# The context's layer norm moved to cross attention and its key and value projection to the routing stage

## The diff under test

The cross attention pipeline now also loads each context tile, computes its mean and variance on VectorE, normalises it on GpSimd and stores it to DRAM. The routing stage loads the normalised tiles, turns them on TensorE, applies gain and shift on ScalarE, projects them to 512 columns, copies them and stores them to a second DRAM tensor: tile 0, and the turning of tile 1, ahead of the gating, the rest behind it. The perceiver loads these keys and values instead of making them. The projection's weights are loaded at the start of cross attention instead of in windowed attention. The core of the diff:

```diff
--- before.py
+++ after.py
...
+    k.cn_dram = nc.dram_tensor("context_normalised", (B, P, C), F32).ap()
+    k.pair_dram = nc.dram_tensor("context_keys_values", (B, P, 2 * D), F32).ap()
...
+                    sp.wait_ge(cn_ready, n - 1)
+                    sp.dma_start(token[:, s, :], k.ctx_tok[bass.ds(n, 1)].rearrange("a s c -> (a s) c")).then_inc(
+                        token_loaded[s], 16)
...
+                if st.has(1):
+                    n, s = st.n(1), st.slot(1)
+                    sp.wait_ge(cn_ready, n + 1)
+                    sp.dma_start(k.cn_dram[bass.ds(n, 1)].rearrange("a s c -> (a s) c"), cn[:, s, :]).then_inc(
+                        cn_kept[s], 16)
...
-                    inverse_root(k, pool, rstd[:], mv[:, 1:2], rstd_steps, n)
+                    kinds = 2 if cross else 1
+                    inverse_root(k, pool, rstd[:, 0:kinds], mv[:, 0:kinds, 1], rstd_steps, n)
+                    if cross:
+                        pool.wait_ge(rstd_steps, 2 * n + 2)
+                        after(pool, cn_kept[n % 2], 16 * (n // 2))
+                        nc.gpsimd.tensor_scalar(cn[:, n % 2, :], token[:, n % 2, :], mv[:, 1, 0:1], rstd[:, 1:2],
+                                                ALU.subtract, ALU.mult).then_inc(cn_ready, 1)
 ...
-                    nc.vector.bn_stats(stats[:], row(k.x, n)).then_inc(ln, 1)
+                    t = nc.vector.bn_stats(stats[:, 0, :], row(k.x, n))
+                    if cross:
+                        dve.wait_ge(token_loaded[s], 16 * (st.use(0) + 1))
+                        t = nc.vector.bn_stats(stats[:, 1, :], token[:, s, :])
+                    t.then_inc(ln, 1)
                     after(dve, xn_ready, n)
+                    if cross:
+                        after(dve, cn_ready, n)
                     hold(dve, ln, n + 1)
-                    nc.vector.bn_aggr(mv[:], stats[:]).then_inc(mv_ready, 1)
+                    t = nc.vector.bn_aggr(mv[:, 0, :], stats[:, 0, :])
+                    if cross:
+                        t = nc.vector.bn_aggr(mv[:, 1, :], stats[:, 1, :])
+                    t.then_inc(mv_ready, 1)
...
+        p_ct = ctx.enter_context(nc.psum_tensor("r_p_ct", [P, 512], F32))
+        p_pair = [ctx.enter_context(nc.psum_tensor(f"r_p_pair{i}", [P, 512], F32)) for i in range(2)]
+        c_t, pair = sb("c_t", [P, 2, KD, P]), sb("pair", [P, 2, 2 * D])
+        cn, cn_loaded = sb("cn", [P, 2, C]), [sem("cn0"), sem("cn1")]
+        ct_ready, ct_copied, pair_ready, pair_copied = (
+            sem("ct_ready"), sem("ct_copied"), sem("pair_ready"), sem("pair_copied"))
+        kept = [sem("kept0"), sem("kept1")]
...
+        @block.sync
+        def _(sp):
+            for b in range(2):
+                sp.dma_start(cn[:, b, :], k.cn_dram[b]).then_inc(cn_loaded[b], 16)
+            for b in range(N):
+                if 1 <= b < N - 1:
+                    sp.wait_ge(ct_ready, b)
+                    sp.dma_start(cn[:, (b + 1) % 2, :], k.cn_dram[b + 1]).then_inc(cn_loaded[(b + 1) % 2], 16)
+                sp.wait_ge(pair_copied, b + 1)
+                sp.dma_start(k.pair_dram[b], pair[:, b % 2, :]).then_inc(kept[b % 2], 16)
+            sp.wait_ge(kept[0], 16 * (N // 2))
+            sp.wait_ge(kept[1], 16 * (N // 2))
...
+            def context_copied(b):
+                act.wait_ge(ct_ready, b + 1)
+                after(act, pair_ready, b - 1)
+                for i, rows in enumerate((P, C - P)):
+                    t = nc.scalar.activation(c_t[0:rows, b % 2, i, :], p_ct[0:rows, i * P:(i + 1) * P], ACT.Identity,
+                                             bias=k.col("xb", i, rows), scale=k.col("xg", i, rows))
+                t.then_inc(ct_copied, 1)
+
+            def projected_copied(b):
+                act.wait_ge(pair_ready, b + 1)
+                after(act, kept[b % 2], 16 * (b // 2))
+                nc.scalar.copy(pair[:, b % 2, :], p_pair[b % 2][:]).then_inc(pair_copied, 1)
+
+            context_copied(0)
+            context_copied(1)
+            projected_copied(0)
             for n in range(N):
                 act.wait_ge(t_ready, n + 1)
                 after(act, logits_ready, n - 1)
                 nc.scalar.copy(xn_t[:, n % 2, :], p_t[n % 2][:, 0:D]).then_inc(t_copied, 1)
+            for b in range(2, N):
+                context_copied(b)
+                projected_copied(b - 1)
+            projected_copied(N - 1)
...
+            def context_turned(b):
+                after(pe, ct_copied, b)
+                pe.wait_ge(cn_loaded[b % 2], 16 * (b // 2 + 1))
+                nc.tensor.transpose(p_ct[:, 0:P], cn[:, b % 2, 0:P], k.const("ident"))
+                nc.tensor.transpose(p_ct[0:C - P, P:2 * P], cn[:, b % 2, P:C], k.const("ident")).then_inc(ct_ready, 1)
+
+            def context_projected(b):
+                pe.wait_ge(ct_copied, b + 1)
+                after(pe, pair_copied, b - 1)
+                for i, rows in enumerate((P, C - P)):
+                    t = nc.tensor.matmul(p_pair[b % 2][:], c_t[0:rows, b % 2, i, :], k.wc[0:rows, i, :], start=i == 0,
+                                         stop=i == KD - 1)
+                t.then_inc(pair_ready, 1)
+
+            pe.wait_ge(k.loaded["wc"], 32)
+            context_turned(0)
+            context_turned(1)
+            context_projected(0)
             for n in range(N + 1):
                 if n < N:
                     turned(n)
...
             ranked(N // G - 1)
+            for b in range(2, N):
+                context_turned(b)
+                context_projected(b - 1)
+            context_projected(N - 1)
...
-                if not isinstance(st.pair, int) or 1 <= st.step < N:
-                    n, s = st.n(-1), st.slot(-1)
-                    sp.wait_ge(cn_ready, n - 1)
-                    sp.dma_start(token[:, s, :], k.ctx_tok[bass.ds(n, 1)].rearrange("a s c -> (a s) c")).then_inc(
-                        token_loaded[s], 16)
+                if st.has(0) and (not isinstance(st.pair, int) or st.pair > 0):
+                    n, s = st.n(0), st.slot(0)
+                    sp.wait_ge(qk_ready, n - 1)
+                    sp.dma_start(pair[:, s, :], k.pair_dram[bass.ds(n, 1)].rearrange("a p d -> (a p) d")).then_inc(
+                        pair_loaded[s], 16)
...
-                if st.has(0):
-                    n, s = st.n(0), st.slot(0)
-                    after(pool, in_ready, n)
-                    hold(pool, rstd_ready, st.step + 1)
-                    nc.gpsimd.tensor_scalar(cn[:], token[:, s, :], mv[:, 2, 0:1], rstd[:, 2:3], ALU.subtract,
-                                            ALU.mult).then_inc(cn_ready, 1)
...
-                    for i, src in enumerate((p_c, p_l)):
+                    for i, src in enumerate((pair[:, s], p_l)):
...
-                    act.wait_ge(proj_ready, 3 * n + 2)
                     after(act, ss_ready, n)
+                    act.wait_ge(pair_loaded[st.slot(1)], 16 * (st.use(1) + 1))
+                    square_of(2, pair[:, st.slot(1)])
+                    act.wait_ge(proj_ready, 2 * n + 2)
                     square_of(0, p_q)
                     square_of(1, p_l)
-                    act.wait_ge(proj_ready, 3 * n + 3)
-                    square_of(2, p_c)
                 if st.has(6):
...
-                    nc.tensor.transpose(p_in[:, P:2 * P], xn[:, P:D], ident)
-                    nc.tensor.transpose(p_in[:, 2 * P:3 * P], cn[:, 0:P], ident)
-                    nc.tensor.transpose(p_in[0:C1, 3 * P:4 * P], cn[:, P:C], ident).then_inc(in_ready, 1)
+                    nc.tensor.transpose(p_in[:, P:2 * P], xn[:, P:D], ident).then_inc(in_ready, 1)
...
-                if st.has(1):
-                    n = st.n(1)
-                    pe.wait_ge(in_copied, 2 * n + 2)
-                    project(p_c[:], 2, wc)
```

More of the change, by code:

```diff
@@ L219, in decoder @@
         k.loaded = {n: ctx.enter_context(nc.semaphore(n + "_loaded")) for n in (
-            "consts", "bias", "ffn", "wa0", "wa1", "wp", "ws", "fill", "wg")}
+            "consts", "bias", "ffn", "wa0", "wa1", "wp", "ws", "fill", "wg", "wc")}
         def const(name, table=CONSTS, t=k.sb_c):
@@ L236, in decoder @@
             linear_attention(k, x_seq, cols, bias, expert_bias, consts, consts16)
+            k.wc = first.enter_context(nc.sbuf_tensor("wc", [P, KD, 2 * D], F32))
             softmax_attention(k, 0)
@@ L239, in decoder @@
             experts(k)
-        k.wq, k.wl, k.wc, k.wo = (sb("p_wq", [P, KD, D]), sb("p_wl", [P, KD, 2 * D]), sb("p_wc", [P, KD, 2 * D]),
-                                  sb("p_wo", [P, KD, D]))
+        k.wq, k.wl, k.wo = sb("p_wq", [P, KD, D]), sb("p_wl", [P, KD, 2 * D]), sb("p_wo", [P, KD, D])
         k.wr, k.down, k.up = sb("s_wr", [P, KD, E]), sb("s_down", [P, E, KD * F1 + 1]), sb("s_up", [P, E, D])
@@ L642, in softmax_attention @@
         if cross:
-            ctx_t = sb("ctx_t", [P, 2, KD, P])
+            ctx_t, token = sb("ctx_t", [P, 2, KD, P]), sb("token", [P, 2, C])
```

(78 more changed lines are left out.)

## The computation

```python
    x = x + _L0_attn_ref(...)
    x = x + _L0_xattn_ref(_layernorm(x), ctx_768, ...)           # cross attention
    x = x + _L0_ffn_ref(_layernorm(x), ...)                      # routing and experts
    x = x + _L1_attn_ref(_layernorm(x), ...)
    x = x + _L1_xattn_ref(ctx_768, _layernorm(x), mask, ...)     # perceiver
    x = x + _L1_ffn_ref(_layernorm(x), ...)

def _L1_xattn_ref(x, latents, mask, ...):                        # here x is the context
    xn = layernorm(x, ln_x_g, ln_x_b)
    ln = layernorm(latents, ln_l_g, ln_l_b)
    q = ln @ Wq.T
    kv = jnp.concatenate([xn @ Wkv.T, ln @ Wlkv.T], axis=1)
    k, v = (kv[..., :INNER], kv[..., INNER:])
    qn = rmsnorm(q, qn_g) * SCALE
    kn = rmsnorm(k, kn_g)
    ...
```

## The kernel as it stood

| what | before |
|---|---|
| median of 3 runs | 1005.37 us (1003.69 to 1006.86) |
| the profiled execution | 1011.5 us, its span 1009.8 us |
| TensorE busy | 867.0 us (86%) |
| VectorE busy | 594.8 us (59%) |
| ScalarE busy | 381.5 us (38%) |
| GpSimd busy | 308.0 us (31%) |
| granted TensorE clock, whole span | 0.918 of full |
| routing: first statistics to last scatter | 346.50 to 384.73 us |
| first load of the experts' stage | 389.47 us |
| perceiver: first context statistics | 764.4 us |

### One profiled run, no edit

How to read it: one execution, slowest core, us unless ns; L and a number is a source line. 1 busy time by engine, 2 the same in 40 slices (tenths; PEclk the granted TensorE clock), 3 DMA queues, 4 the chain that set the end, 5 groups by cost and what they waited for, 6 DMA issues and landing times. The chain is left out here.

```text
span 1009.8 us, 23025 instructions
## 1 busy us (share of the span) xinstructions
PE 867.0 (86%) x7603; PEld 651.7 (65%) x7604; DVE 594.8 (59%) x1498; ACT 381.5 (38%) x1108; POOL 308.0 (31%) x463
## 2 busy tenths in 40 slices
PE   3888886699999584999999499999984799999985
PEld 1444443588888474999999377777862456666663
DVE  2688887456666453343433168778762467777762
ACT  1343443144444210212122024343431367776752
POOL 2455544433110151000000252323103354544321
PEclk9899998599999856999999789999996799999996
DMA  6796121797211011111102410000000000000000
GB/s 202 263 384 241 63 69 53 246 343 275 66 43 38 1 53 53 38 36 36 36 34 70 133 36 12 17 12 10 1 2 16 9 9 9 19 19 18 14 14 31
DMA packets 48426, 76.38 MB, mean 76 GB/s; under 512 B 5796, under 2 KB 34628, under 8 KB 48232
## 3 DMA queue, kind: packets, MB, share of 16 engines
q1 hardware_dynamic: 33224, 41.64, 12.5%
q0 software_dynamic: 6992, 23.99, 6.8%
q10 hardware_dynamic: 8144, 9.89, 2.9%
HBM read 43.11 MB, written 32.39 MB: 75 GB/s over the span
## 5 line engine op out<-in xcount | busy, mean ns | idle before, releaser
L785 ACT ACTIVATE a_prob<-a_p_s 128x512 f32<-128x512 f32 x128 | 70.3, 612 | 53.8 <-PE a_p_s L1052 53.8
L1419 PEld LDWEIGHTS e_p_h<-e_xs_t,e_w_now 128*128 128x128 f32 x736 | 88.0, 196 | 2.0 <-issue 0.9
L856 DVE TENSOR_REDUCE a_smax<-a_p_s 128x4 f32<-128x512 f32 x128 | 79.5, 683 | 16.1 <-PE a_p_s L977 15.8
L1419 PE MATMUL e_p_h<-e_xs_t,e_w_now 128*128 128x128 f32 x736 | 88.2, 279 | 0.5 <-issue 0.5
L1405 PE MATMUL e_p_y<-w,e_hidden_t 128*128 x368 | 83.2, 379 | 0.0
L1405 PEld LDWEIGHTS e_p_y<-w,e_hidden_t 128*128 128x128 f32 x368 | 68.1, 190 | 8.6
L1357 DVE TENSOR_SCALAR e_hidden_t<-e_p_h,e_b_now 128x128 f32<-128x128 f32 x92 | 25.9, 343 | 75.2 <-PE e_p_h L1419 75.2
L1341 ACT ACTIVATE e_hidden_t<-e_p_h,e_b_now 128x128 f32<-128x128 f32 x92 | 26.3, 368 | 112.3 <-PE e_p_h L1419 112.3
L559 PE MATMUL l_p_q<-l_wq,l_xn_t 128*128 128x512 f32 x128 | 66.1, 643 | 0.0
L1323 POOL DMA_DIRECT2D experts_output<-e_y x23 | 12.5, 544 | 168.6 <-DVE e_y L1375 168.6
L171 POOL TENSOR_SCALAR a_rstd<-a_mv 128x1 f32<-128x1 f32 x32 | 6.1, 190 | 168.3 <-DVE a_mv L879 168.2
(11 more groups left out here) (279 smaller groups left out, 2086.7 us busy)
## 6 DMA issues: line engine op xcount, KB each, us to landing
w<-in_w_w SPq DMA_DIRECT2D x16, 1024.0 KB, 13.6
tokens_by_expert<-a_zero POOLq DMA_DIRECT2D x16, 1024.0 KB, 9.7
context_values<-l_values ACTq DMA_DIRECT2D x16, 256.0 KB, 2.2
a_v<-context_values SPq DMA_DIRECT2D x16, 256.0 KB, 2.7
e_xs<-tokens_by_expert SPq DMA_DIRECT2D x23, 128.0 KB, 2.0
experts_output<-e_y POOLq DMA_DIRECT2D x23, 128.0 KB, 2.0
x<-in_x_seq SPq DMA_DIRECT2D x4, 512.0 KB, 5.8
context_turned<-l_ctx_t ACTq DMA_DIRECT2D x16, 128.0 KB, 1.9
```

The lines of the kernel that those rows point to most:

```text
L785: nc.scalar.activation(prob[:, i, :], p_s[i][:], ACT.Exp).then_inc(exp_ready, 1)
L856: nc.vector.tensor_reduce(smax[:, i, 0:4], halves(p_s[i][:]), AX.X, ALU.max).then_inc(max_ready, 1)
L1419: t = nc.tensor.matmul(o, w1_now[:, s, i, j * P:(j + 1) * P], xs_t[:, i, :], start=i == 0, stop=i == KD - 1)
```

## Measured

Run time went up by 9.6%.

The kernel takes 1104.09 us (median of 4 runs, 1101.61 to 1108.10) against 1006.12 us before (1003.69 to 1011.21): 1.0957 times as long, with a 95% interval of 1.0918 to 1.0996. That is 98 us slower. The profiled execution took 1103.32 us with a span of 1101.7 us.

A forecast was written before the change was run, and what follows sets the result against it. TensorE was taken to bound the perceiver, and a serial load-to-copy chain at half clock the routing after the last gate. 1005 + 90 routing + 2 cross attention - 27 perceiver = 1070 us, 8 in 10 between 1040 and 1086.

The forecast's parts named there:

- the tail of the routing: Routing stage after the last gate: load, turning, projection and copy of each context run serially, stage ending 95 us later.
- The rival: Routing stage: loads run ahead of copies, about 2 us a tile, routing grows 20 us, kernel 1000 us; faster given 0.04.
- The half clock there: Routing stage after the last gate: clock 0.50, so a context's four matmuls cost about 3.7 us, twice 1.88.
- some rise: Routing stage: clock mostly low but rising somewhat, so 90 us is counted; at the full clock it would be 63 us.
- The length of a turn: Routing stage, per context: load 1.9, transposes 0.67, matmuls 3.7, copy 0.55, issue and semaphores 0.4; given as 7.3 us, thirteen times.
- The context work ahead of the gating: Routing stage's prologue: context work fits in the wait for the first statistics, about 1 us late.
- 2 us in all: Cross attention: 0.5 us of VectorE and 1 us of GpSimd work more per tile, off TensorE's path; 2 us longer.
- 27 us as kept: Perceiver: 2.1 us of TensorE work leaves each of 16 tiles, 34 us; other chains become limits, so 27 us is gained.

## Review

### Why the prediction was right in direction and wrong in size

The main cause of the slowdown is the context's turning (transposing) and projection in the routing stage, which grew from 43.0 to 148.6 us, while the whole span grew by 91.9 us. With that work left out the stage took 43 us again and the kernel 996.44 us. The larger part of the growth, 65 us, comes from one late load: the sync engine issued the load of the next context only behind the wait for the previous pair, so that load, turning, projection and copy followed one another, 7.74 us for each context (a turn). With the loads alone issued one place earlier a turn took 2.95 us and the kernel 1035.85 us. Of the 4.8 us that the late load costs a turn, 2.8 us are the wait and 2.0 us the half clock that comes with it.

The prediction was 1070 us, between 1040 and 1086; the kernel took 1104.09 us, outside that range. Its forecast of slower, and the reason for it, held. Its sum was 90 for the routing, 2 for cross attention and 27 off for the perceiver, 65 in all, and the spans differ by 91.9. What failed is the size of five terms.

- That the tail of the routing, the part behind the gating, is serial, and why: right. The changed order of that load alone took 68 us off the kernel. The rival, loads that run ahead of the copies at 2 us a context, did not happen as the kernel is written; even when the loads were made to run ahead, a context took 2.95 us.
- The half clock there: right, and the last step away from it wrong. The stage at the low clock was priced at 95 us, and then cut to 90 for "some rise", for which no number stood. TensorE's granted clock was 0.51 over the tail of the stage (382 to 497 us), the level of 1.2 GHz but for one short rise, although it was busy 69 of 115 us; ahead of thirteen of the fourteen contexts it waited 3.2 to 3.6 us for the load. With matmuls that nobody needs put into that wait, the clock went to 1.00, 2.4 GHz, and the kernel took 1077.41 us. The Trainium skill, in "TensorE: Matmul & The Clock Gate", section "HAM oscillation — how this bites in real kernels", describes a loop of matmuls in which TensorE waits so long for a DMA between two bursts that every burst starts at the low clock. The trace agrees, and here the bursts also ended at it: four matmuls took 3.92 us instead of 2.08.
- The length of a turn, a sum of load, turning, matmuls, copy and issue: mis-sized, 7.3 against 7.74 us, thirteen times, 6 us. (Its five terms add up to 7.2.) The price of the load was taken from loads of the same size in the perceiver, 1.9 us to landing; here it was 2.3 us. The four matmuls took 3.92 us instead of 3.7, and the turning ahead of them held them up by 0.45 us instead of 0.67. The 0.4 us for issue and semaphores held, as the store issued ahead of the load took 0.34 us of the sync engine.
- The context work ahead of the gating, said to fit in the wait for the first statistics, "about 1 us late", and not in the sum: mis-sized. From the stage's first statistics to the end of the last gating matmul took 28.1 us before and 33.2 us after, 5 us more. The first context's load landed only 2.8 us into the stage, and the four matmuls of its projection, 3.92 us at the half clock (357.81 to 361.73 us), stand between the first normalised tokens, ready at 357.5 us, and their turning at 361.65 us.
- Cross attention, "2 us in all": mis-sized; from its first statistics to those of the routing it took 7.9 us longer. The term counted VectorE's and GpSimd's busy time, and the larger new cost was a wait on a transfer. Up to the statistics of the sixth tile, while the pipeline fills, the stage took 34.2 us instead of 28.9, 5.3 us more, and there VectorE waited 9.9 us in four places for context tiles. The first four of these loads took 4.6 us to land (their median); the DMA engines were busy for 0.98 of that stretch, before the change too, and whether their load or the order of issue makes the landing late was not tried. From the sixth tile to the sixteenth a step took 9.25 us instead of 9.01, 2.3 us in all, without any such wait; its cause is open. The first two of the following lines of the timeline show one of the four waits:

```profile
190.88 0.42 DVE L891 BATCH_NORM_STATS2 a_stats<-x 128x6 f32<-128x256 f32 x1
194.86 0.36 DVE L894 BATCH_NORM_STATS2 a_stats<-a_token 128x6 f32<-128x192 f32 x1 [3.56 <-DMA a_token<-in_ctx]
...
967.26 0.33 PE L1906 MATMUL p_p_q<-constants,p_qk 128*128 128x128 f32 x1 [0.20 <-DVE p_qk L1769]
...
973.65 0.27 PE L1970 MATMUL p_p_k<-bias_rows,constants 128*128 128x256 bf16 x1 [0.56 <-DVE p_shifted L1824]
```

- The perceiver, "27 us as kept": mis-sized, 21.2 us. From the statistics of the sixth tile to those of the eleventh a tile took 11.44 us before (824.00 to 881.18 us) and 10.45 us after (927.91 to 980.16 us), so only 1.0 us came of the 2.1 us of TensorE work that left each of them; 9.1 of the 21.2 us lie in the first five tiles. The last two of the lines above show where TensorE now waits, both times for VectorE; TensorE's busy share of the steady stretch fell from 92% to 87%. That VectorE's order is the next limit was only read from these waits and not tried.

Against the sum, by the starts of the stages, this makes up 27 of the 34 us that were missed: 15.6 us in the routing (6 by the turns, 5 by the work ahead of the gating, 5 by the cut for a rising clock), 5.8 in the perceiver, 5.9 in cross attention, and 0.4 less in the rest of the span. The other 7 us belong to no stage: the profiled execution of before took 1011.5 us, 6.1 us more than the 1005 us that the sum started from, and that of after 0.8 us less than its median. The range was too narrow for five terms that all leaned to the same side.

### What to carry to other kernels

When work is moved into a stage where its engine is idle, write down the order of every queue that serves it, the sync engine's too: a load that stands behind a wait for the previous result makes a serial chain out of double buffers. The Trainium skill, in "DMA: Bandwidth & Descriptors", section "Rules for kernel authors", advises to issue the DMA early, compute, and wait late; here the early issue was worth 65 us of the 106 us that the stage had grown. And price the moved work at the clock of the place where it goes: a projection that cost 1.9 us in the perceiver cost 3.9 us in the routing stage.

Even with early loads and the full clock the move lost. Each context then took 2.95 us in the tail of the routing, behind the gating, and gave back 1.3 us in the perceiver (21.2 us over 16), of the 2.1 us that its TensorE work took there: 40 us for 21. So ask not what the work costs where it is now, but what its going away gives back there.

### What the runs showed of the hardware

Adding work made the kernel faster. Six matmul records with no use in each of fourteen turns, 2.84 us a turn, put where TensorE had waited 3.2 to 3.6 us for a load, raised the granted clock from 0.51 to 1.00 and shortened each turn from 7.74 to 5.72 us, 27 us on the whole kernel.

TensorE's busy share alone doesn't tell the clock. In the tail of the routing stage with the late loads TensorE was busy 69 of 115 us and had 0.51; with early loads and a third of the projection's input features left out (one run) it was busy 6.07 of 10 us, with waits of 0.4 to 1.7 us, and had 0.88. In the routing stage before the change TensorE was busy 13.65 of 15 us, with turnings and matmuls of 8 columns, and had 0.50; with early loads it was busy 8.32 of 10 us, mostly with matmuls of 512 columns, and had 1.00. What keeps the clock low in the stage before the change was not tried.
